# The last four transposes of the probabilities ahead of the V product, and all four scalings as broadcast products

## What was changed

The four transposes of block 2 (`turned(2)`) are issued right behind those of blocks 0 and 1, so ahead of the V product in the steps that have one, and all four scalings are `tensor_tensor` with the inverse sum broadcast along the row.

```diff
                 if has(LAG_S):
                     m, v = PAIRS * bb + u - LAG_S, (u - LAG_S) % 2
                     pool.wait_ge(inv_ready, m + 1)
-                    pool.tensor_tensor(probs[:, v, 0, 0:SKV], probs[:, v, 0, 0:SKV],
-                                       inv_sum[:, v, 0:1].to_broadcast([P, SKV]), ALU.mult).then_inc(normed, 1)
-                    for i in range(1, 4):
-                        pool.tensor_scalar(probs[:, v, i, 0:SKV], probs[:, v, i, 0:SKV],
-                                           inv_sum[:, v, i:i + 1], None, ALU.mult).then_inc(normed, 1)
+                    for i in range(4):
+                        pool.tensor_tensor(probs[:, v, i, 0:SKV], probs[:, v, i, 0:SKV],
+                                           inv_sum[:, v, i:i + 1].to_broadcast([P, SKV]), ALU.mult).then_inc(normed, 1)
...
                     pe.wait_ge(normed, 4 * (PAIRS * bb + u - LAG_T + 1))
                     turned(0)
                     turned(1)
+                    turned(2)
                 if p in V_STEPS and has(0):
...
-                if has(LAG_T):
-                    turned(2)
                 if p in L_STEPS and exists(b + 1) and exists(b):
                     transposes(bb, u // PAIRS + 1, L_STEPS[p])
```

## The program it belongs to

```python
x_ = layer_norm(ctx, ln1_g, ln1_b)
l = layer_norm(_layernorm(x), ln2_g, ln2_b)
q = l @ Wq                                   # 256 rows
kv = concatenate([x_, l], axis=1) @ Wkv      # 77 + 256 = 333 rows
k, v = split(kv, 2, axis=-1)                 # 16 heads each
w = softmax(einsum('bhqd,bhkd->bhqk', q * scale, k * scale))
out = einsum('bhqk,bhkd->bhqd', w, v)        # heads joined again, then @ Wo
x = x + tanh(g_xattn[0]) * (out @ Wo)
x = x + tanh(g_ffn[0]) * ffn(_layernorm(x))  # router, top 2 of 16 experts, and a shared expert
```

## Where the time went without the edit

| what | value |
|---|---|
| time, median of 3 runs | 1431.81 us (1431.76 to 1432.57) |
| the profiled execution | 1431.75 us, span 1429.9 us |
| granted TensorE clock, mean of the span | 0.942 |
| PE busy, whole span | 1251.3 us (88%) |
| PE busy, 300 to 500 us | 194.00 of 200 us, clock 0.99 |
| ACT, DVE, POOL busy, 300 to 500 us | 103.84, 131.80, 106.65 us |
| POOL L978, scaling by tensor_scalar | 384 times, mean 1123 ns |
| POOL L975, scaling by broadcast product | 128 times, mean 739 ns |

### Profiler output for the unedited kernel

How to read it: one execution, slowest core, us unless ns; L and a number is a source line. 1 busy time by engine, 2 the same in 40 slices (tenths; PEclk the granted TensorE clock), 3 DMA queues, 4 the chain that set the end, 5 groups by cost and what they waited for, 6 DMA issues and landing times. The chain is left out here.

```text
span 1429.9 us, 28261 instructions
## 1 busy us (share of the span) xinstructions
PE 1251.3 (88%) x8890; PEld 1032.0 (72%) x8891; DVE 867.5 (61%) x2100; ACT 620.2 (43%) x1887; POOL 717.9 (50%) x829
## 2 busy tenths in 40 slices
PE   2899999999999999999999999999979560999990
PEld 1688888788878777877887778787869450788770
DVE  4666667566656666675666667675553730566565
ACT  2555555555445554555454545555534210222320
POOL 1654645454555555554555555554540377577600
PEclk9999999999999999999999999999985685999995
DMA  4400000000000000000000001000033122455338
GB/s 143 137 22 1 22 2 22 2 22 4 19 22 1 22 1 22 1 22 4 20 22 1 22 1 40 2 1 1 1 97 88 38 98 102 144 160 163 125 106 245
DMA packets 62883, 70.26 MB, mean 49 GB/s; under 512 B 8176, under 2 KB 57280, under 8 KB 62784
## 3 DMA queue, kind: packets, MB, share of 16 engines
q1 hardware_dynamic: 55584, 49.89, 11.8%
q0 software_dynamic: 6912, 18.92, 3.6%
q10 hardware_dynamic: 288, 0.00, 0.0%
HBM read 35.15 MB, written 33.63 MB: 48 GB/s over the span
## 5 line engine op out<-in xcount | busy, mean ns | idle before, releaser
L978 POOL TENSOR_SCALAR probs<-probs,inv_sum 128x333 f32<-128x333 f32 x384 | 425.0, 1123 | 0.0
L1008 ACT ACTIVATE probs<-st,neg_max 128x333 f32<-128x333 f32 x512 | 268.5, 538 | 265.6 <-DVE neg_max L1143 265.6
L975 POOL TENSOR_TENSOR probs<-probs,inv_sum 128x333 f32<-128x333 f32 x128 | 94.6, 739 | 463.4 <-DVE inv_sum L1157 463.4
L1143 DVE TENSOR_REDUCE neg_max<-st 128x2 f32<-128x666 f32 x256 | 205.9, 846 | 164.6 <-PE st L1239 164.6
L1223 PE MATMUL st<-ident,probs 128*128 128x128 f32 (+1 forms) x1536 | 203.8, 273 | 1.9 <-POOL probs L978 1.9
L1257 PE MATMUL ov<-PT,V 128*64 128x256 f32 (+1 forms) x1536 | 197.6, 393 | 0.3 <-issue 0.3
L1223 PEld LDWEIGHTS st<-ident,probs 128*128 128x128 f32 (+1 forms) x1536 | 182.4, 143 | 18.2 <-POOL probs L978 2.7
L1239 PE MATMUL st<-K_hl,Q_hl 64*128 64x334 f32 x1536 | 154.0, 331 | 25.7 <-issue 11.4
L1193 PE MATMUL pj<-wkv,lT 128*128 128x512 f32 (+1 forms) x576 | 159.3, 412 | 13.3 <-DVE Q_hl L1166 12.9
L1178 DVE COPY PT<-st 128x512 f32<-128x512 f32 x256 | 163.7, 681 | 1.4 <-PE st L1223 1.4
L1239 PEld LDWEIGHTS st<-K_hl,Q_hl 64*128 64x128 f32 x1536 | 121.0, 188 | 48.0 <-issue 40.9
(11 more groups left out here) (158 smaller groups left out, 1635.4 us busy)
## 6 DMA issues: line engine op xcount, KB each, us to landing
slots_x<-zeros SPq DMA_DIRECT2D x80, 128.5 KB, 2.8
xs<-slots_x SPq DMA_DIRECT2D x80, 128.5 KB
yg<-routed_y SPq DMA_DIRECT2D x32, 256.0 KB, 3.5
out<-X SPq DMA_DIRECT2D x32, 128.0 KB, 3.3
stage<-in_L_xattn_Wkv SPq DMA_DIRECT2D x4, 512.0 KB, 3.8
X<-in_x SPq DMA_DIRECT2D x2, 1024.0 KB, 9.3
w_gu<-in_L_ffn_expert_gate_w SPq DMA_DIRECT2D x2, 960.0 KB, 9.5
w_gu<-in_L_ffn_expert_up_w SPq DMA_DIRECT2D x2, 960.0 KB, 11.0
```

Source lines behind the costliest of these rows:

```text
L975: pool.tensor_tensor(probs[:, v, 0, 0:SKV], probs[:, v, 0, 0:SKV], inv_sum[:, v, 0:1].to_broadcast([P, SKV]), ALU.mult).then_inc(normed, 1)
L978: pool.tensor_scalar(probs[:, v, i, 0:SKV], probs[:, v, i, 0:SKV], inv_sum[:, v, i:i + 1], None, ALU.mult).then_inc(normed, 1)
L1008: nc.scalar.activation(probs[:, v, i, 0:SKV], st_bank(i)[:, 0:SKV], ACT.Exp, bias=neg_max[:, v, i:i + 1], accum_out=sums[:, v, i:i + 1]).t ...
L1143: nc.vector.tensor_reduce(neg_max[:, v, 2 * i:2 * i + 2], st[i][:, :, 0:SKV], AX.X, ALU.max, negate=True).then_inc(maxed, 1)
```

## Forecast, written ahead of the run

TensorE was taken to set the pace of the attention stage, hardly standing still. 1431.8 + 33 (loss in steps with V) - 6 (gain in steps with V and rows) gave about 1458 us, with 1444 to 1466 holding it 8 times in 10.

## Measured

The edit cost 1.9% of the run time.

The kernel after takes 1459.64 us (median of 8 runs, 1454.78 to 1461.23) where the kernel before, timed beside it, takes 1431.78 us (1430.33 to 1434.41). The ratio is 1.0191, with a 95% interval from 1.0178 to 1.0203: 1.9% slower, some 28 us. The forecast was 1458 us, and slower.

A forecast was written before the change was run, and what follows sets the result against it.

The forecast's parts named there:

- The main cause: Attention stage, steps with V: next scores wait for ScalarE's third copy, taken after the V copy; chain about 1.26 us.
- The loss in a step with V: Five steps of a batch, 80 in all: V ends about 0.42 us later, chain behind it unchanged; about +33 us.
- The wait in front of the scores: TensorE, steps with V after the change: it would stand waiting some 0.3 us before the next scores.
- The gain in the step with V and the row transposes: Moved transposes fill V's 0.40 us bank wait, row transposes cover most of the chain; 15 times 0.38, about -6 us.
- GpSimd's shorter scalings: Scalings fall from 1.12 to 0.74 us each but end over 2 us early; gain nothing, or a microsecond or two.
- The path to the other side: Scores do not hang on ScalarE's copy, only the bank wait is filled: about 1425 us; chance of faster 0.07.

## Looking back

### Why the prediction was right, and where a size was off

**The main cause, forecast and shown.** The kernel is slower by 28 us (1431.78 to 1459.64) because ScalarE copies the third block of transposes behind the V copy, and the next scores wait for that copy. In a step with V, ScalarE's chain (the V copy, the third copy, then the scores) lasts about 1.3 us from the end of V, before the change and after it: from the start of V to the scores it was 2.89 us and is 2.90 us. Before the change TensorE did four transposes (about 0.44 us) and the output product in that time; now it does the transposes ahead of V, V ends later by as much, and TensorE stands still for 0.55 us in front of the scores. The trace of the kernel after shows 90 waits for that copy, 45.2 us in all; most are such, and in the steps that also transpose the next rows they are 0.21 us. The proof is the kernel after with ScalarE's two copies exchanged and nothing else: the waits are gone and it takes 1405.6 us, 54 us less than the kernel after and 25 us less than the kernel before. No run exchanged the copies with the transposes left behind V, so how these 25 us divide between the two is open. The Trainium skill, "Trainium Architecture — The Big Picture", section "Inside one NeuronCore", says that each engine has an instruction stream of its own and that engines meet only through semaphores; this pair of runs agrees, as an exchange in ScalarE's stream alone took away TensorE's 45.2 us of waits.

**The loss in a step with V: right, with sizes that were off.** The prediction said that V ends later by four transposes and the scores with it, and took 0.42 us in each of 80 steps (five in each of 16 batches), +33 us. Its own figures for twelve and for eight transposes, 1.47 and 1.03 us, differ by 0.44. The traces show +0.45 us in three steps of a batch and +0.35 and +0.34 us in two, where V had waited a little for its bank before and the moved transposes filled that too: 2.04 us a batch, +33 us. That the smaller 0.42 met the average over the five steps so well is luck. The wait in front of the scores was forecast as 0.3 us and is 0.55: in the kernel after, the output product starts at 508.21, just before V ends (508.38) in the step shown, and its six products take 0.87 us together where they took 0.96 behind the transposes, so TensorE runs out of work sooner. That wait was no term of the sum.

**The gain in the step with V and the row transposes: right in its direction, its size too large.** V waited 0.40 us for its bank in this step, and the prediction took nearly all of it as gain, 0.38 us each, about -6 us, because the row transposes would cover most of ScalarE's chain. They did not cover enough: 0.21 us of waiting for the same copy appeared there as well, and the step went from 4.49 to 4.26 us, -0.23 each and some -3.5 us in 15 steps. With the move made in that step alone the kernel took 1427.1 us against 1430.2; V started as late as before there, and only the stretch from V to the scores fell, from 3.06 to 2.92 us, down to what ScalarE's chain takes.

**GpSimd's shorter scalings: right.** The prediction gave them nothing, or a microsecond or two, since they end long before they are needed. With the scalings changed alone the kernel took 1428.12 us against 1430.16 (ratio 0.9984, 0.9973 to 0.9995). With the move made, they change nothing clear of the noise: 1459.64 us with the new scalings (beside 1431.78), 1459.31 us with the old ones (beside 1430.16). 155 us less work on an engine with slack bought 2 us.

**The path to the other side did not come about.** The prediction's rival was that the scores do not hang on ScalarE's copy, so that only the wait for the bank is filled and the time falls to about 1425 us. Only with the two copies exchanged are the scores free of that wait, and then the time, 1405.6 us, is well under 1425. What the rival left out is that the chain on ScalarE had set the pace before the change too: with it out of the way an ordinary step with V takes 3.51 us from transposes to scores, where it took 3.68 before, though no list of waits had shown that 0.17 us.

**The sum** was 1431.8 + 33 - 6 = 1458 (rounded down from 1458.8); by the traces it is 1431.8 + 33 - 3.5, about 1461, and the measurement says 1459.6.

### What to carry to other kernels

Before work is moved forward on the busiest engine, look at what it was hiding: here four transposes stood in the shadow of a copy chain on another engine, the profile showed no wait there to speak of, and the hint was only that the scores started 0.15 us after a ScalarE copy had ended (at 497.33 and 497.18 in one such step). When a producer is moved forward, its consumer's place in its own engine's order has to move with it; moving the transposes cost 28 us, and moving their copy too made it a gain of 25 us. A count of waits that shrinks (15 to 3 in front of V) says nothing until the waits behind it are counted as well.

### What the runs showed of the hardware

A broadcast `tensor_tensor` on GpSimd over 128x333 floats takes 0.741 us, the `tensor_scalar` with a per-partition scalar from memory 1.123 us for the same result. VectorE's cast within SBUF (`lT`, 128x334) shows whether GpSimd gets in its way. Minimum, median and maximum of 32 in ns, in the kernel before, in the kernel with the move in one step (both with the old scalings) and in the kernel with the scalings alone (new):

```profile
L1102 DVE CAST lT<-lT x32: 333/336/437, 19.0 to 958.2; 128x334 fp32r<-128x334 f32 x32
```

```profile
L1102 DVE CAST lT<-lT x32: 334/478/661, 18.7 to 952.1; 128x334 fp32r<-128x334 f32 x32
```

```profile
L1100 DVE CAST lT<-lT x32: 333/335/338, 18.7 to 955.2; 128x334 fp32r<-128x334 f32 x32
```

With the old scalings the cast fell together with GpSimd's work in some steps, and there it took up to twice as long; how often depends on where the steps put it, as the first two lines show. With the new ones GpSimd was done before the cast came, so these runs do not say whether the new form would disturb it less. That this is contention between the two engines is read from these times and from their overlap in the timelines; no run isolated it. One such place in the kernel before:

```profile
504.45 1.12 POOL L978 TENSOR_SCALAR probs<-probs,inv_sum 128x333 f32<-128x333 f32 x1
504.77 0.41 DVE L1102 CAST lT<-lT 128x334 fp32r<-128x334 f32 x1
```

The Trainium skill, "SBUF — State Buffer", section "Who interferes with whom", says that a cast of VectorE can take a port pair that it shares with GpSimd, and that the instruction that comes second is then blocked fully until the first is done. The longer casts agree that the two disturb each other, but not with a full block: the cast above began 0.32 us into a scaling and was over, 0.07 us later than alone, while the scaling still ran.
